# A recommender head with complex attention: interference accumulated in PSUM, softmax for two states at once, one summed state turned per half

## The diff under test

- Interference: the product with the summed weight (sx) goes to one bank, ScalarE copies it to the bank beside it (the seed), and the products of int_Wr and int_Wi with VectorE's two combinations of the turned streams (`combine`) are accumulated onto the two banks. ScalarE copies both banks out (`take_z`). The real and imaginary parts by VectorE are gone. The last state is done in two halves of 256 columns.
- The softmax of the scores is done for two states at once. The order of the states' work on TensorE, ScalarE and VectorE is by pairs.
- The value projections have no bias product; the bias is added by ScalarE where the outputs are turned, in four pieces of 128 columns.
- VectorE adds the four weighed states per half (`add_weighed`), and TensorE turns the sum: 4 transposes in the place of 32 products.
- The norm comes from ScalarE's running sums of squares, not from TensorE. The copy of the top layer's rows moves from ScalarE to VectorE.
- The units lie in device memory in the order in which they are loaded.

The diff, cut to its core:

```diff
-            group(out, m.s_t[:, ri, :, n * D:(n + 1) * D], u, True, False)
-            add_bias(out, (name,)).then_inc(s.tensor_done, 1)
-            if (name, n) == ("v_i", N - 2):
-                turn_out(0, 0)
+            last = group(out, m.s_t[:, ri, :, n * D:(n + 1) * D], u, True, name[0] == "v")
+            if name[0] != "v":
+                last = add_bias(out, (name,))
+            last.then_inc(s.tensor_done, 1)
...
+    def sum_product(n, at=slice(0, D), half=""):
+
+        out = begin(("sx" + half, n))
+        pe.wait_ge(s.sum_loaded[n], 32)
+        pe.wait_ge(s.at_turned, n + 1)
+        whole(out[:, at], turned_real(m, n), weight_sum_of(m, n), True, True, at=at).then_inc(s.tensor_done, 1)
+
+    def add_product(ri, n, at=slice(0, D), half=""):
+
+        kind = "wi" if ri else "wr"
+        u = U_OF["int_" + STREAMS[ri], n]
+        wait_loaded(u)
+        pe.wait_ge(s.seeded, n + 1 + (half == "_b"))
+        pe.wait_ge(s.combined, 2 * n + ri + 1)
+        whole(bank(m, (kind + half, n))[:, at], turned_combination(m, n, ri), raw_of(m, u), False, True, at=at,
+              shared=True).then_inc(s.tensor_done, 1)
+
+    for f in range(0, N, 2):
+        turn_out(0, f)
+        output(0, f)
+        turn_out(1, f)
+        output(1, f)
+        turn_attention(0, f)
+        turn_out(0, f + 1)
+        turn_attention(1, f)
+        sum_product(f)
+        output(0, f + 1)
+        turn_out(1, f + 1)
+        add_product(0, f)
+        output(1, f + 1)
+        turn_attention(0, f + 1)
+        add_product(1, f)
+        turn_attention(1, f + 1)
+        if f + 1 < N - 1:
+            sum_product(f + 1)
+            add_product(0, f + 1)
+            add_product(1, f + 1)
     for half in range(2):
-        for part in ("rr", "ii", "ss"):
-            interfere(part, N - 1, half_of(half), part + "_" + "ab"[half])
-
-
-    sums = [[begin(("sums_" + pair, half)) for pair in "ab"] for half in range(2)]
+        sum_product(N - 1, half_of(half), "_" + "ab"[half])
+    for half in range(2):
+        add_product(0, N - 1, half_of(half), "_" + "ab"[half])
+        add_product(1, N - 1, half_of(half), "_" + "ab"[half])
+
+    sums = [[bank(m, ("sums_" + pair, half)) for pair in "ab"] for half in range(2)]
...
-        out = begin(("turn_sup", half))
-        for j in range(N):
-            pe.wait_ge(s.weighed, N * half + j + 1)
-            for ri in range(2):
-                for c in range(C // 2):
-                    block = weighed(m, j)[:, ri, (half * C // 2 + c) * P:(half * C // 2 + c + 1) * P]
-                    at = (ri * C // 2 + c) * P
-                    last = nc.tensor.matmul(out[:, at:at + P], block, m.identity[:, :], start=(j, ri, c) == (0, 0, 0),
-                                            stop=j == N - 1, skip_group_check=True)
-        last.then_inc(s.tensor_done, 1)
+        pe.wait_ge(s.summed, half + 1)
+        turn(("turn_sup", half), summed(m, half))
...
-    out = begin(("norm",))
-    for half in range(2):
-        pe.wait_ge(s.sup_squared, half + 1)
-        for k in range(C):
-            last = nc.tensor.matmul(out[:, 0:1], sup_squares(m, half)[:, k * P:(k + 1) * P], m.ones[:, :],
-                                    start=(half, k) == (0, 0), stop=(half, k) == (1, C - 1))
-    last.then_inc(s.tensor_done, 1)
...
+    pe.wait_ge(s.z_turned, 1)
+    for k in blocks_of[0]:
+        for to in range(C):
+            turned_product(outs[to // 2], w, D, to, m.turned[:, 0, :], k, start=(k, to % 2) == (0, 0))
+    pe.wait_ge(s.top_taken, 1)
+    for c in range(C):
+        nc.tensor.matmul(outs[c // 2][:, c % 2 * P:(c % 2 + 1) * P], top_rows(m)[:, c * P:(c + 1) * P], m.identity[:, :],
+                         start=False, stop=False, skip_group_check=True)
+    pe.wait_ge(s.z_turned, 2)
+    for to in range(C):
+        turned_product(outs[to // 2], w, D, to, m.turned[:, 0, :], C - 2)
...
     def out_turned(ri, n):
+
         task = ("turn_out_" + STREAMS[ri], n)
         done(task)
-        if n:
-            done(("o_" + STREAMS[ri], n - 1))
-        nc.scalar.copy(m.turned[:, ri, :], bank(m, task)).then_inc(s.out_turned, 1)
+        if n >= 2:
+            done(("o_" + STREAMS[ri], n - 2))
+        for c in range(C):
+            cols = slice(c * P, (c + 1) * P)
+            last = nc.scalar.activation(out_room(m, ri, n)[:, cols], bank(m, task)[:, cols], ACT.Identity,
+                                        bias=value_bias(m, ri, c))
+        last.then_inc(s.out_turned, 1)
...
+    def seed(n, at=slice(0, D), half=""):
+
+        done(("sx" + half, n))
+        act.wait_ge(*emptied(s, BANK_BEFORE["seed" + half, n]))
+        nc.scalar.copy(bank(m, ("seed" + half, n))[:, at], bank(m, ("sx" + half, n))[:, at]).then_inc(s.seeded, 1)
+
+    def take_z(n, at=slice(0, D), half=""):
+        done(("wi" + half, n))
+        nc.scalar.copy(interfered(m, n)[:, :, at], pair_banks(m, n, half)[:, :, at]).then_inc(s.z_taken, 1)
...
-    split_hi(U_OF["top", 0, 3])
+    split_hi(U_OF["top", 0, G - 1])
     split_hi(U_OF["v_r",])
+    split_hi(U_OF["v_i",])
+    for n in range(N):
+        take_small("v_r", n)
     magnitude(0)
-    split_hi(U_OF["v_i",])
+    take_small("v_i", 0)
     exponential(0)
-    take_small("v_r", 0)
-    take_small("v_r", 1)
-    take_small("v_r", 2)
-    magnitude(1)
-    take_small("v_r", 3)
-    exponential(1)
-    for n in range(N):
+    for n in range(1, N):
         take_small("v_i", n)
-        if n == N - 2:
-            out_turned(0, 0)
-    attention_rows(0, 0)
-    out_turned(0, 1)
-    attention_columns(0, 0)
-    attention_rows(0, 1)
-    out_turned(1, 0)
-    take_rr(0)
-    magnitude(2)
-    attention_rows(1, 0)
-    exponential(2)
-    out_turned(1, 1)
-    attention_columns(1, 0)
-    attention_rows(1, 1)
-    out_turned(0, 2)
-    out_turned(1, 2)
-    for n in range(1, N - 1):
-        for ri in range(2):
-            attention_columns(ri, n)
-        if n > 1:
-            squares(n - 1)
-            guess(n - 1)
-        attention_rows(0, n + 1)
-        attention_rows(1, n + 1)
-        if n == 1:
-            magnitude(3)
-        take_rr(n)
-        if n == 1:
-            exponential(3)
-            squares(0)
-            guess(0)
-        for ri in range(2):
-            if n + 2 < N:
-                out_turned(ri, n + 2)
-            else:
-                attention_columns(ri, n + 1)
+    for f in range(0, N, 2):
+        out_turned(0, f)
+        attention_rows(0, f)
+        out_turned(1, f)
+        attention_rows(1, f)
+        attention_columns(f)
+        out_turned(0, f + 1)
+        seed(f)
+        attention_rows(0, f + 1)
+        out_turned(1, f + 1)
+        attention_rows(1, f + 1)
+        attention_columns(f + 1)
+        take_z(f)
+        if f + 1 < N - 1:
+            magnitude(1)
+            seed(f + 1)
+            exponential(1)
+            take_z(f + 1)
+    for half in range(2):
+        seed(N - 1, half_of(half), "_" + "ab"[half])
+    for n in range(2):
+        squares(n)
+    for n in range(2):
+        guess(n)
     act.wait_ge(s.strength_loaded, 16 * N)
...
-        take_rr(N - 1, half_of(half), "rr_" + "ab"[half])
         squares(N - 1, half_of(half), N + half)
+        take_z(N - 1, half_of(half), "_" + "ab"[half])
         guess(N - 1, half_of(half), N + half)
...
+        nc.scalar.activation(sup_squares(m, half), summed(m, half), ACT.Square,
+                             accum_out=m.sup_norm[:, half:half + 1]).then_inc(s.sup_squared, 1)
...
-    def sum_turned(n):
-
-        dve.wait_ge(s.at_turned, 2 * n + 2)
+    def difference(n):
+
+        done(("turn_at_i", n))
+        dve.wait_ge(s.at_turned, n + 1)
         if n >= 2:
-            done(("ss", n - 2))
-        nc.vector.tensor_tensor(turned_sum(m, n), attention_turned(m, n)[:, 0, :], attention_turned(m, n)[:, 1, :],
-                                ALU.add).then_inc(s.turned_summed, 1)
-
-    def real_part(n, at=slice(0, D), name="ii", place=None):
-
-        done((name, n))
-        dve.wait_ge(s.rr_taken, place or n + 1)
-        step(nc.vector.tensor_tensor(q_of(m, 1, n)[:, at], q_of(m, 0, n)[:, at], bank(m, (name, n))[:, at], ALU.add))
-        stepped()
-        nc.vector.tensor_tensor(q_of(m, 0, n)[:, at], q_of(m, 0, n)[:, at], bank(m, (name, n))[:, at],
-                                ALU.subtract).then_inc(s.r_made, 1)
-
-    def imaginary_part(n, at=slice(0, D), name="ss", place=None):
-        done((name, n))
-        dve.wait_ge(s.r_made, place or n + 1)
-        nc.vector.tensor_tensor(q_of(m, 1, n)[:, at], bank(m, (name, n))[:, at], q_of(m, 1, n)[:, at],
-                                ALU.subtract).then_inc(s.i_made, 1)
+            done(("wr", n - 2))
+        nc.vector.tensor_tensor(turned_combination(m, n, 0), bank(m, ("turn_at_i", n)), turned_real(m, n),
+                                ALU.subtract).then_inc(s.combined, 1)
+
+    def negative_sum(n):
+
+        if n >= 2:
+            done(("wi", n - 2))
```

(174 more changed lines are left out.)

185 lines of the change are left out of this document (71 added, 114 removed).

## What the kernel has to compute

```python
sr = enc(er_...); si = enc(ei_...)        # x @ W1.T, layer norm, gelu, @ W2.T: N=4 states of D=512
qr, kr, vr = (heads(sr @ W.T + b) ...);  qi, ki, vi = (heads(si @ W.T + b) ...)
ar = jnp.einsum('bhnd,bhmd->bhnm', qr, kr) + jnp.einsum('bhnd,bhmd->bhnm', qi, ki)
ai = jnp.einsum('bhnd,bhmd->bhnm', qi, kr) - jnp.einsum('bhnd,bhmd->bhnm', qr, ki)
mag = jnp.sqrt(ar ** 2 + ai ** 2 + 1e-08) * HD ** (-0.5)
w = jax.nn.softmax(mag, axis=-1)
out_r = jnp.einsum('bhnm,bhmd->bhnd', w, vr)     # reshaped to (B, N, D); out_i the same with vi
attn_r = out_r @ Wo_r.T + bo_r
attn_i = out_i @ Wo_i.T + bo_i
R = jnp.einsum('bnd,ned->bne', attn_r, int_Wr) - jnp.einsum('bnd,ned->bne', attn_i, int_Wi)
I = jnp.einsum('bnd,ned->bne', attn_r, int_Wi) + jnp.einsum('bnd,ned->bne', attn_i, int_Wr)
phase = jnp.arctan2(Ii * Rj - Ri * Ij, Ri * Rj + Ii * Ij)
f = jnp.cos(phase) * strength[..., None]
sup_r = jnp.einsum('bijd,bjd->bd', f, R);  sup_i = jnp.einsum('bijd,bjd->bd', f, I)
norm = jnp.sqrt(jnp.sum(sup_r ** 2 + sup_i ** 2, axis=-1, keepdims=True) + 1e-08)
mr = sup_r @ meas_Mr.T - sup_i @ meas_Mi.T;  mi = sup_r @ meas_Mi.T + sup_i @ meas_Mr.T   # of sup / norm
amp = jnp.sqrt(mr ** 2 + mi ** 2)
z = gelu(_ln(amp @ post_W.T + post_b))
h = relu(concat([z, r_x]) @ W_top1 + b_top1);  h = relu(h @ W_top2 + b_top2);  y = h @ W_top3
```

## Where the time went without the edit

| | |
|---|---|
| time, median of 3 executions | 457.92 us |
| lowest of them | 455.56 us |
| span of the profiled execution, slowest core (core 0) | 453.5 us |
| spans of all 8 cores | 449.2 to 453.5 us |
| mean granted TensorE clock, core 0 | 0.981 |
| TensorE matmul busy | 410.0 us (90%) |
| VectorE busy | 339.5 us (75%) |
| ScalarE busy | 244.9 us (54%) |
| HBM read | 102.72 MB, 226 GB/s over the span |

### Its profile

The page is one execution under the profiler, slowest core; times in us unless marked ns, Lnnn a source line. Parts: engine busy times, 40 slices in busy tenths (PEclk is TensorE's granted clock), DMA queues, the critical chain, the costliest instruction groups (busy, mean ns, idle before and its releaser), DMA issues.

```text
span 453.5 us, 4497 instructions; the slowest of 8 cores (449.2 to 453.5 us)
## 1 busy us (share of the span) xinstructions
PE 410.0 (90%) x1722; PEld 306.3 (68%) x1722; DVE 339.5 (75%) x306; ACT 244.9 (54%) x290; POOL 16.0 (4%) x22
## 2 busy tenths in 40 slices
PE   0989997999989879999999999999899699968987
PEld 0667775887767768788777788875454255858856
DVE  1778777978897977499777999999797874793030
ACT  2566566788779889345777538232423355311232
POOL 2500000000000000000000000110000000000000
PEclk9999999899999989999999999999999899989998
DMA  7999999999999977239999328699978912000000
GB/s 215 321 345 343 340 340 342 327 338 343 343 346 326 311 257 278 94 104 312 335 344 341 139 92 249 186 311 305 310 217 277 232 47 69 2 0 1 0 0 1
DMA packets 15223, 103.01 MB, mean 227 GB/s; under 512 B 2057, under 2 KB 2190, under 8 KB 2914
## 3 DMA queue, kind: packets, MB, share of 16 engines
q1 hardware_dynamic: 13394, 93.85, 61.7%
q0 software_dynamic: 1520, 8.74, 7.6%
q10 hardware_dynamic: 288, 0.13, 0.1%
HBM read 102.72 MB, written 0.00 MB: 226 GB/s over the span
## 4 chain that ended last, share of the span: by engine, by line
PE 51%; DMA 21%; DVE 12%; ACT 11%; issue 4%; SPq 1%; ACTq 0%; DVEq 0%
PE banks L438 26%; DMA raw<-in_units 21%; PE banks L449 13%; DVE lo L1003 7%; ACT hi L727 4%; PE banks L651 3%; ACT full L748 2%; PE banks L465 2%; PE banks L457 2%; PE banks L677 2%; PE banks L636 2%; PE banks L601 2%; ACT late L924 1%; DVE h L1003 1%; ACT L748 1%
## 5 line engine op out<-in xcount | busy, mean ns | idle before, releaser
L1003 DVE TENSOR_TENSOR lo<-raw,hi 128x2048 fp32r<-128x2048 f32 x74 | 168.5, 2289 | 48.9 <-ACT hi L727 48.9
L727 ACT CAST hi<-raw 128x2048 fp32r<-128x2048 f32 x74 | 140.9, 1914 | 55.6 <-DMA raw<-in_units 52.5
L438 PE MATMUL banks<-hi,x 128*128 128x512 f32 x288 | 74.4, 401 | 13.1 <-ACT hi L727 13.1
L438 PEld LDWEIGHTS banks<-hi,x 128*128 128x128 f32 x288 | 54.0, 192 | 26.5 <-issue 15.2
L438 PE MATMUL banks<-hi,h 128*128 128x512 f32 x256 | 65.7, 400 | 0.6 <-ACT hi L727 0.6
L438 PEld LDWEIGHTS banks<-hi,h 128*128 128x128 f32 x256 | 48.3, 192 | 10.9 <-issue 1.0
L438 PE MATMUL banks<-hi,s_t 128*128 128x512 f32 x192 | 53.0, 397 | 0.0
L438 PE MATMUL banks<-lo,x 128*128 128x512 f32 x144 | 42.1, 415 | 3.9 <-DVE lo L1003 3.5
L438 PEld LDWEIGHTS banks<-hi,s_t 128*128 128x128 f32 x192 | 35.9, 188 | 8.4 <-issue 0.2
L438 PEld LDWEIGHTS banks<-lo,x 128*128 128x128 f32 x144 | 26.8, 195 | 15.0 <-DVE lo L1003 10.0
L438 PE MATMUL banks<-lo,h 128*128 128x512 f32 x128 | 34.6, 392 | 1.8 <-DVE lo L1003 1.6
(11 more groups left out here) (153 smaller groups left out, 419.9 us busy)
## 6 DMA issues: line engine op xcount, KB each, us to landing
raw<-in_units SPq DMA_DIRECT2D x84, 1024.0 KB, 11.0
sums<-in_units POOLq DMA_DIRECT2D x8, 1024.0 KB, 13.1
home<-in_units SPq DMA_DIRECT2D x4, 1024.0 KB, 11.9
z<-in_x SPq DMA_DIRECT2D x4, 256.0 KB, 10.7
raw<-in_top SPq DMA_DIRECT2D x1, 512.0 KB, 3.2
rows<-in_bias_rows POOLq DMA_DIRECT2D x1, 256.0 KB, 3.5
prod<-in_bias_rows POOLq DMA_DIRECT2D x2, 38.0 KB, 7.8
identity<-in_identity ACTq DMA_DIRECT2D x1, 64.0 KB, 6.7
```

The costliest lines, as they stand in the source:

```text
L438: product = nc.tensor.matmul(out, stationary[:, of, c * P:(c + 1) * P], w[part][:, c, :], start=start and here == (passes[0], 0), stop=sto ...
L727: nc.scalar.copy(split_of(m, u)[0], raw_of(m, u)).then_inc(s.hi_done, 1)
L1003: return nc.vector.tensor_tensor(out, whole, hi.bitcast(F32), ALU.subtract)
```

## A guess before measuring

VectorE's scores and values set the pace until about 362 us, then its late chain to the last cosines decides. 457.9 + 11 + 2 - 5 = 466, less 1 us saved before 380 us: 465 us, range 457 to 471.

## Timing with the edit

Slower: a run takes 2.3% more time than it did.

The changed kernel took 466.48 us (median of 4 executions, 465.67 to 467.29) against 456.74 us before: a ratio of 1.0227, 95% interval 1.0192 to 1.0262. It is slower by 9.7 us. A few executions of some kernels here, the one of 492.71 us before and one of 495.50 us in the last experiment among them, had one die at a lower granted clock throughout; the ratios leave them out.

What follows compares the result with a forecast made beforehand.

Steps and rivals of the forecast that it cites:

- The wait in the lists: VectorE's `combine(3)` behind `length2`, `unit`, `cosines`, needing ScalarE's squares behind state 3's seeds: last cosines 418 us, not 406.8, +11 us.
- Which hole costs: VectorE's work from about 388 us to the last cosines decides; TensorE idles about 12 us meanwhile.
- The lost clock, +2 us: TensorE's products after its idle time run slower (eight took 5.30 us after idling, others 3.60): 2 us added.
- The saving at the end, -5 us: At the end, identity products become 4 transposes and norm's products go, less VectorE's adding and 0.9 us of top rows: -5 us.
- The stretch before 380 us, -1 us: Before 380 us, ahead of VectorE's late chain: 1 us taken off for what is saved there.

Runs made afterwards that it cites:

- the last experiment: The changed kernel with the top layer's rows handled as in the kernel before: 465.41 us (4 executions), ratio 1.0194 to the kernel before.
- run 14: Not a label, but a verb and a time; said of the changed kernel with squares and guesses of states 0 and 1 moved ahead: 456.48 us.

## Afterwards

### Why the prediction was right, and where it was off

**The main cause of the outcome, stated outright.** The change made the kernel 9.7 us slower (ratio 1.0227) because ScalarE's squares of states 0 and 1 were put behind the seeds of state 3. VectorE's chain of lengths, units and cosines begins with these squares, and it now began at 389.0 us in place of 361.7 on the slowest cores; VectorE sat idle 22.57 us before it, and its last cosines ended 11.4 us later (medians 417.05 and 405.67 us). Of these, 2.5 us were there already at the last turned stream and 8.9 us came behind it. With nothing but these squares and guesses moved ahead the kernel took 456.48 us, a ratio of 1.0030 to the kernel before, so that 9 of the 9.7 us are theirs by the times; by the traces it is 8.6 us, between the last turned stream and the last cosines. With the twelve diagonals moved ahead too it took 453.17 us, 0.5% faster than before.

**The wait in the lists: right.** The prediction said that `combine(3)`, which makes VectorE's two combinations of the last state's turned streams, stands behind the cosines of the first states and these behind squares that come after both seeds of state 3; that VectorE would start near 388 us and end its last cosines near 418 us, 11 us late, with TensorE idle about 12 us meanwhile. Measured on the slowest core: 389.0 us, 419.9 us and 13.16 us of idle time; 11.4 us late by the medians of the cores. Why the list alone sets this is read from the rows: `combine(3)` had its inputs at 384.1 us and a free engine, and ran at 399.94. The Trainium skill, in PSUM — Partial Sum Buffer, section Engine vs sequencer instructions, says that the queues of ScalarE and VectorE are strict FIFO; by that rule, a call that waits holds all calls behind it, and the trace agrees: VectorE did nothing for 22.57 us while `combine(3)` stood ready behind the waiting call for the last 4.9 us of them.

**Which hole costs: right.** The prediction took VectorE's late chain for the path, and TensorE's idle time for something that happens meanwhile. With `combine(3)` alone moved ahead, TensorE's 13.16 us wait vanished and the time fell by only about 3 us (462.99 us), of which the trace shows 1.2 us up to the last cosines. The large idle time on TensorE was in the main a symptom; the path ran through VectorE.

**The lost clock, +2 us: right in size, wrong in place.** The prediction put it on the products behind the long idle time. They did slow, 8.95 us for 32 products against 7.07 us where there was no wait, but VectorE was busy until 409.6 us with state 2 and would not have used them sooner. So this term cost nothing on the path. A granted clock below the full one cost time further on instead, which the prediction did not name: on four of the eight cores it was 0.81 from 436 to 446 us, and 32 products of the measurement took 8.66 us; on the other four it was 0.91 to 1.00 and they took 7.14 us. The time from the last cosines to the end of the span was 44.9 to 45.3 us on the first four cores, the slowest core among them, and 42.8 us on the others. That the size of the term was met there is chance.

**The saving at the end, -5 us: mis-sized.** It measured -2.0 us in the medians (from the last cosines to the copy of y 42.3 us in place of 44.3). On a core at full clock the first parts came out as said: from the last cosines to the measurement's first product 6.5 us in place of 7.6, and from there to the transposes of z 22.3 in place of 27.0, together 5.8 us less. Some of this went on the four cores with the clock of 0.81. More went behind: from the transposes of z to y it took 12.3 us (medians 459.34 less 447.07) in place of 9.6, where the prediction had 0.9 us for the top rows. With the top rows alone put back it was 1.2 us less from the last cosines to y. The rest goes with the clock, as far as the traces show: the products of z and of the top rows ran at a mean granted clock of 0.61 to 0.68 on all eight cores, where four cores of the kernel before had the products of z at 1.00 (3.81 us for 32 of them on cores 1, 2, 5 and 6, 5.43 or 5.44 us on the others). Just ahead of the transposes TensorE idled 3.06 us in place of 1.97; but with the top rows put back this was 1.97 us again, and the products of z took 5.40 to 6.50 us even so. Why the clock stayed up on four cores of the kernel before is open.

**The stretch before 380 us, -1 us: wrong in sign.** The last turned stream came 2.5 us later (medians 381.25 against 378.75), though the bias products were gone. VectorE ended the values only 0.8 us later (361.17 against 360.33). TensorE on the slowest core, first of the kernel after and then of the kernel before:

```profile
354.14 3.67 PE L495 MATMUL banks<-home,turned 128*128 128x512 f32 x8 [1.76 <-issue]
...
359.81 3.67 PE L495 MATMUL banks<-home,turned 128*128 128x512 f32 x8 [1.33 <-issue]
...
```

```profile
357.65 0.65 PE L465 MATMUL banks<-identity,qk 128*128 128x128 f32 x4 [3.86 <-DVE qk L1160]
...
378.78 1.04 PE L465 MATMUL banks<-identity,rows 128*128 128x128 f32 x8
379.65 3.60 PE L449 MATMUL banks<-sums 128*128 128x512 f32 x8
...
```

From the last of these waits to the last turned stream TensorE has no idle time in either kernel, and the stretch is 24.3 us (359.8 to 384.15) where it was 22.2 us (357.65 to 379.82). It holds one group of eight products more: the third product of state 2, 3.60 us, stood behind the last turned streams before (379.65 us), and in the new order it stands ahead of the last one (380.11 us). Ahead of the stretch, TensorE waits 1.76 and 1.33 us for two of ScalarE's four-piece copies of state 2, which take 1.15 us where one copy took 0.59. This was read from the traces, not tested by a run.

In all, the forecast was 465 us and +7 us, of the terms +11, +2, -5 and -1. The measured 466.5 us is +9.7, by the medians of the traces +9.4: +11.4 with the later turned stream in it, nothing for the products behind the idle time, and -2.0. The term of +2 us cost too much in the sum and those of -5 and -1 us saved too much, so the misses cancelled in part; that is luck. The absolute number came so close partly also because the kernel before measured 456.74 us with the fourth execution and not 457.92. The prediction gave 0.60 to a time within 2% and 0.35 to slower; the interval of the ratio, 1.0192 to 1.0262, has the 2% inside it.

### What to carry to other kernels

When the calls of several engines are reordered together, follow for each call not its own inputs but what stands ahead of it in its engine's list, and across the engines: here the squares and guesses of two states, six short ScalarE operations that came to run 14 us earlier (386.11 against 372.15 us for VectorE's first length, medians), were worth 2% of the kernel. Of two idle stretches with one source, the one on the busiest engine is not by that the one that costs: TensorE's 13.16 us were worth about 3 us, VectorE's 22.57 us about 9. Take away one at a time, and see whether the wait turns up further down the chain. Work that fills a gap can come to cost its own duration when it is moved out of it: the eight products of the top rows (1.05 us in TensorE's gap behind post, 1.25 us behind the transposes of z, on the slowest cores) were worth 1.2 us there.

### What the runs showed of the hardware that was not expected

A granted clock of 0.81, neither 2.4 GHz nor half of it, held for 10 us and more. By windows of the timeline of the kernel after, 436 to 446 us and 446 to 452 us (columns: busy us of TensorE, weight loads, VectorE, ScalarE and GpSimd, then the clock, the DMA share and GB/s):

```profile
core 0: us, PE busy (x) PEld busy (x) DVE busy (x) ACT busy (x) POOL busy (x), PEclk, DMA share, GB/s
436.00:446.00 10.00, 7.53 (x27) 4.77 (x26) 3.07 (x10) 3.93 (x11) 0.00 (x0) 1.00 0.00 0
446.00:452.00 6.00, 4.78 (x23) 4.46 (x24) 1.25 (x3) 2.49 (x5) 0.00 (x0) 0.58 0.00 0
...
core 5: us, PE busy (x) PEld busy (x) DVE busy (x) ACT busy (x) POOL busy (x), PEclk, DMA share, GB/s
436.00:446.00 10.00, 10.00 (x35) 7.49 (x34) 1.33 (x5) 3.93 (x10) 0.00 (x0) 0.81 0.00 0
446.00:452.00 6.00, 2.63 (x8) 0.92 (x6) 3.27 (x8) 2.02 (x4) 0.00 (x0) 0.81 0.00 0
...
```

Cores 2, 3, 4 and 5 had 0.81 in the first of these windows, the others 0.91 to 1.00. In windows of 2 us the first four stay at 0.81 from 430 us (cores 2 and 3) or 436 us (cores 4 and 5) to 446 us, and the other four are at 1.00 or at 0.50, or between the two where it changed. On core 3 the clock fell while TensorE was in the first 32 products of the measurement, without a pause (0.89 from 428 to 430 us, 0.81 from then on). In the kernel with `combine(3)` alone moved ahead, cores 6 and 7 had the 0.81 from 430 us on; in the kernel before no core held it.

The Trainium skill, in TensorE: Matmul & The Clock Gate, section Seeing it yourself, tells of a peak-current limiter that takes a whole die to 13/16 of the clock (81.2%). The level agrees with the 0.81 here. That it takes a whole die does not: here two cores of each die had it while their neighbours did not. Whether it is the same limiter no run here shows.
